# Third attention of a two-layer hybrid model: which transfers and which GpSimd work stand in the first block, and the order of the attention's phases

### What does this kernel compute?

```python
# third attention: B=1, S=1024, D=256, H=16 heads of Dh=16, X is already normalized once
def _L1_attn_a_ref(X, ln_w, ln_b, W_in, W_out):
    mu = jnp.mean(X, axis=-1, keepdims=True)
    var = jnp.mean(jnp.square(X - mu), axis=-1, keepdims=True)
    Xn = (X - mu) * jax.lax.rsqrt(var + LN_EPS) * ln_w + ln_b
    Q, K, V = jnp.split(jnp.einsum('bsd,df->bsf', Xn, W_in), 3, axis=-1)   # then split in heads
    Q, K = (_rope(Q), _rope(K))
    scores = jnp.einsum('bhqd,bhkd->bhqk', Q, K) / jnp.sqrt(jnp.float32(Dh))
    probs = jax.nn.softmax(scores, axis=-1)
    ctx = jnp.einsum('bhqk,bhkd->bhqd', probs, V)
    ctx = ctx.transpose(0, 2, 1, 3).reshape(B, S, D)
    return jnp.einsum('bsd,df->bsf', ctx, W_out) + X       # X: the kept residual

def reference(...):
    x = L0_attn_a_x
    x = x + _L0_attn_a_ref(_layernorm(x), ...)
    x = x + _L0_ffn_ref(_layernorm(x), ...)
    x = x + _L0_attn_b_ref(_layernorm(x), ...)
    x = x + _L0_ffn_ref(_layernorm(x), ...)
    x = x + _L1_attn_a_ref(_layernorm(x), ...)
    x = x + _L1_ffn_ref(_layernorm(x), ...)
    x = x + _L1_attn_b_ref(_layernorm(x), ...)
    x = x + _L1_ffn_ref(_layernorm(x), ...)
    return x
```

### Which lines change?

SyncE issues only the two stacks of group 0 in the first block; the six others and the output weights are issued by SyncE in the block of the third attention, without a wait for the stores to DRAM, which the first two stacks have waited for. GpSimd's eight `keep` instructions move into that block as well and lose their semaphore. The phases of the third attention run group by group, (0,0), (0,1), (1,0), (1,1) and so on, where they ran (0,0), (1,0), (0,1), (1,1).

```diff
-    def keep(self, pool, r, t):
-
-        nc, core = self.core.nc, self.core
-        pool.wait_ge(self.inverted, 2 * r + t // 4 + 1)
-        nc.gpsimd.tensor_scalar(core.xn[:, t, :], core.x[:, t, :], self.mv[:, t, 0:1], self.inv[:, 0, t:t + 1],
-                                ALU.subtract, ALU.mult).then_inc(self.kept, 1)
+    def keep(self, t):
+
+        core = self.core
+        core.nc.gpsimd.tensor_scalar(core.xn[:, t, :], core.x[:, t, :], self.mv[:, t, 0:1], self.inv[:, 0, t:t + 1],
+                                     ALU.subtract, ALU.mult)
...
     PHASES = [(0, 0), (1, 0), (0, 1), (1, 1), (2, 0), (3, 0), (2, 1), (3, 1)]
...
-ATT_C = Attention("c", 16, "pairs", *_all_seen())
+ATT_C = Attention("c", 16, "pairs", *_all_seen(), [(g, h) for g in range(4) for h in range(2)])
...
     def stack(self, sp, h, g, stored):
-        sp.wait_ge(self.parts_stored, 16 * stored)
+        if stored:
+            sp.wait_ge(self.parts_stored, 16 * stored)
...
         c.ones_of_keys(sp)
-        for g in range(4):
-            for h in range(2):
-                c.stack(sp, h, g, 2 * c.per_half)
-        c.load_wo(sp)
+        for h in range(2):
+            c.stack(sp, h, 0, 2 * c.per_half)
...
             self.c.take_part3(pool, n)
-        for t in range(TT):
-            norm.keep(pool, 4, t)
...
-def third_attention(core, c):
+def third_attention(core, c, norm):
...
     with core.nc.Block() as block:
+        @block.sync
+        def _(sp):
+            for g in range(1, 4):
+                for h in range(2):
+                    c.stack(sp, h, g, 0)
+            c.load_wo(sp)
+
+        @block.gpsimd
+        def _(pool):
+            for t in range(TT):
+                norm.keep(t)
+
         @block.tensor
         def _(pe):
             attend.tensor(pe, c.wait_stacked, nothing)
...
```

More of the change, by code:

```diff
@@ L195, in __init__ @@
             core.sem(f"n_{n}") for n in ("gat", "agg", "var", "root", "inv", "newt", "turn"))
-        self.normed_v, self.normed_s, self.kept = core.sem("n_normv"), core.sem("n_norms"), core.sem("n_kept")
+        self.normed_v, self.normed_s = core.sem("n_normv"), core.sem("n_norms")
         self.copied = [core.sem(f"n_copied{k}") for k in range(KC)]
@@ L353, with __init__ @@
     PHASES = [(0, 0), (1, 0), (0, 1), (1, 1), (2, 0), (3, 0), (2, 1), (3, 1)]
-    def __init__(self, tag, kv_heads, rotation, maxima, steps):
+    def __init__(self, tag, kv_heads, rotation, maxima, steps, phases=PHASES):
         self.tag, self.kv_heads, self.rotation, self.maxima, self.steps = tag, kv_heads, rotation, maxima, steps
+        self.PHASES = phases
         self.qk_heads = HEADS + kv_heads
@@ L2527, in program @@
         core.clear_semaphores()
-        third_attention(core, first.c)
+        third_attention(core, first.c, first.norm)
         normalize(core, "n6", core.x, core.xn)
```

### What did one profiled run look like?

The page is one execution under the profiler, slowest core; times in us unless marked ns, Lnnn a source line. Parts: engine busy times, 40 slices in busy tenths (PEclk is TensorE's granted clock), DMA queues, the critical chain, the costliest instruction groups (busy, mean ns, idle before and its releaser), DMA issues. The chain is left out here.

```text
span 2111.3 us, 30156 instructions
## 1 busy us (share of the span) xinstructions
PE 1867.6 (88%) x10530; PEld 1275.2 (60%) x10537; DVE 1055.8 (50%) x1790; ACT 905.3 (43%) x1897; POOL 675.9 (32%) x571
## 2 busy tenths in 40 slices
PE   5899899999996997999999980799986779999997
PEld 3333688878884555788888850133244457777776
DVE  4765444444444553444444450787633435555533
ACT  3577333333333663333333330388841135555531
POOL 4100365666651102666656633000000133223200
PEclk7799899999997999999999995699987579999998
DMA  4300344444412202543444209200005000000000
GB/s 122 89 1 1 103 113 119 117 111 108 108 42 72 66 2 68 140 105 104 109 122 117 73 3 152 32 1 1 1 0 117 0 1 2 1 2 1 1 1 20
DMA packets 139430, 123.86 MB, mean 59 GB/s; under 512 B 84769, under 2 KB 125241, under 8 KB 139161
## 3 DMA queue, kind: packets, MB, share of 16 engines
q1 hardware_dynamic: 139321, 122.41, 23.8%
HBM read 113.57 MB, written 8.65 MB: 58 GB/s over the span
## 5 line engine op out<-in xcount | busy, mean ns | idle before, releaser
L1203 DVE TENSOR_TENSOR e_inner_lo<-e_inner,e_inner_hi 128x512 fp32r<-128x512 f32 x192 | 245.5, 1279 | 402.6 <-ACT e_inner_hi L1172 402.5
L1191 POOL TENSOR_TENSOR e_wsilu<-e_silu,e_rw 128x512 f32<-128x512 f32 x192 | 261.6, 1362 | 236.0 <-ACT e_silu L1166 173.2
L1142 PE MATMUL psum<-e_x_hi,e_w_hi 128*128 128x512 f32 x768 | 305.8, 398 | 6.8 <-DVE e_inner L1211 6.8
L1142 PE MATMUL psum<-e_x_lo,e_w_hi 128*128 128x512 f32 x768 | 301.7, 393 | 0.0
L1142 PE MATMUL psum<-e_x_hi,e_w_lo 128*128 128x512 f32 x768 | 300.9, 392 | 0.0
L1166 ACT ACTIVATE e_silu<-psum 128x512 f32<-128x512 f32 x192 | 114.8, 598 | 358.4 <-PE psum L1142 358.4
L1198 POOL TENSOR_TENSOR e_w_lo<-e_raw,e_w_hi 128x384 fp32r<-128x384 f32 x180 | 220.8, 1227 | 129.9 <-ACT e_w_hi L1179 116.6
L899 DVE TENSOR_REDUCE c_mx<-psum 128x1 f32<-128x1024 f32 x128 | 151.5, 1220 | 88.8 <-PE psum L775 88.8
L1142 PEld LDWEIGHTS psum<-e_x_hi,e_w_hi 128*128 128x128 f32 x768 | 145.8, 190 | 49.1 <-DVE e_inner L1211 17.1
L1157 PE MATMUL psum<-e_inner_hi,e_w_hi 128*128 128x512 f32 x384 | 152.1, 396 | 15.2 <-DVE e_inner_lo L1203 13.2
L1142 PEld LDWEIGHTS psum<-e_x_hi,e_w_lo 128*128 128x128 f32 x768 | 145.5, 190 | 31.3
(11 more groups left out here) (327 smaller groups left out, 3311.7 us busy)
## 6 DMA issues: line engine op xcount, KB each, us to landing
e_rw<-e_rw_dram SPq DMA_DIRECT2D x60, 384.0 KB, 5.1
e_rw<-e_rw_dram SPq DMA_DIRECT2D x60, 256.0 KB, 5.4
e_raw<-in_L_ffn_w_gate SPq DMA_DIRECT2D x64, 192.0 KB, 2.6
e_raw<-in_L_ffn_w_up SPq DMA_DIRECT2D x64, 192.0 KB, 2.5
e_raw<-in_L_ffn_w_down SPq DMA_DIRECT2D x32, 384.0 KB, 3.7
e_rw<-e_rw_dram SPq DMA_DIRECT2D x68, 128.0 KB, 4.9
a_qs<-a_parts_dram SPq DMA_DIRECT2D x48, 64.0 KB, 2.3
b_qs<-b_parts_dram SPq DMA_DIRECT2D x48, 64.0 KB, 2.3
```

Source lines behind the costliest of these rows:

```text
L1142: last = nc.tensor.matmul(bank[u % 2][:], self.w[a][s][:, KC * which + k, j * P:(j + 1) * P], self.x[b][:, k, h * HALF:(h + 1) * HALF], st ...
L1191: self.core.nc.gpsimd.tensor_tensor(self.wsilu[:, u % 2, :], self.silu[:, u % 2, :], self.rw[s][:, j, h * HALF:(h + 1) * HALF], ALU.mult). ...
L1203: self.core.nc.vector.tensor_tensor(self.inner_parts[1][:, u % 3, :], self.inner[:, u % 2, :], self.inner_parts[0][:, u % 3, :], ALU.subtr ...
```

### How fast was the old version?

| what | value |
|---|---|
| time, median of 3 runs | 2114.15 us (2109.99 to 2114.82) |
| the profiled execution's own time | 2113.11 us |
| span of its trace | 2111.3 us |
| TensorE busy | 1867.6 us (88% of the span) |
| VectorE, ScalarE, GpSimd busy | 1055.8, 905.3, 675.9 us |
| mean granted TensorE clock | 0.92 of full speed |

### What did the forecast say?

The prediction took SyncE's issue queue, holding the barrier before the attention, as the bound: 2114.15 us less 31.3 for the earlier start plus 1 for slowed maxima gives 2084 us, between 2075 and 2093.

### Faster or slower?

Run time went down by 1.6%.

The changed kernel takes 2076.45 us as the median of four runs (2071.3 to 2079.57); the kernel before, beside it, 2113.19 us (2109.99 to 2114.82). The ratio is 0.9835 with a 95% interval of 0.9816 to 0.9855, so it is faster by 31 to 39 us. The profiled execution took 2074.05 us, 39.1 us less than that of before.

A forecast was written before the change was run, and what follows sets the result against it.

The forecast's parts named there:

- The mechanism: Ahead of the third attention: SyncE's issue queue holds the barrier, leaving TensorE idle for 58.03 us before its first score matmul.
- the 30 us or so that were summed up: Whole kernel: the attention starts 31.3 us earlier, with 1 us charged against it for slowed maxima.
- The barrier waits for issues: Barrier before the attention: opens 2.43 us behind SyncE's last issue ahead of it, at about 1292.7 us instead of 1327.7.
- Its time for one issue: SyncE's list of stack transfers: each issue comes 0.47 us behind the former, from (1324.84 - 1289.87) / 74.
- The landing of the first group: Attention's start: the 24th transfer lands 6.5 us after issue, at 1296.4 us, so the start is 31.3 us earlier (29.0 to 35.0).
- The residual beside the attention: Attention's start: GpSimd's eight instructions, 9.66 us, run beside the first maxima and may slow them by about 1 us.
- Later groups arrive in time: Within the attention: group 1 has landed by about 1313 us and is wanted at 1334; later groups have more time still.
- The attention carries an earlier start through: Attention to kernel end: TensorE bounds it, 15.88 of 16 us busy, so an earlier start should reach the end.
- The way to end slower: TensorE's clock at the attention: 72 us more at half clock costs some 36 us, about 2120 us; slower given 0.02.
- the time of before: Whole kernel: the unchanged kernel's time from which the forecast subtracted, 2114.15 us.

### Why was the prediction right, and where its sizes were off?

The prediction was 2084 us, between 2075 and 2093; the measured 2076.45 us lies near the lower end. The mechanism was the one named, and the gain was larger than the 30 us or so that were summed up.

**The main cause.** The attention could not start before SyncE had issued 73 more transfers, 0.47 us each, that its first phase did not need; a barrier of all engines stood behind them. Moving those issues behind the barrier shortened TensorE's idle time ahead of the first score matmul from 58.03 to 23.93 us, by 34.1 us, and the kernel by 36.7 us (2113.19 to 2076.45). With that move alone, old order of the phases and residual left in place, the kernel took 2076.75 us, at the same ratio as the whole change (0.9836 against 0.9835).

**The barrier waits for issues: right.** The prediction put the barrier's opening 2.43 us behind the end of SyncE's last issue ahead of it; SyncE's next issue came 2.29 us behind that end and GpSimd's first instruction 2.43 us. Its time for one issue was divided out wrongly, without effect: from the 24th issue to the last there are 73 steps and not 74 in 34.97 us, 0.48 us each on average and 0.47 for most. The number of issues sets the time: with the 24 of group 1 put back ahead of it, the kernel took 2088.82 us, 12.4 us more than the changed kernel, where 24 issues of 0.47 us are 11.3. That it is issues and not bytes showed when half the transfers were issued from ScalarE's queue, all still ahead of the barrier: TensorE's idle time fell to 40.58 us while the transfers moved at 119 to 123 GB/s as before.

**The landing of the first group: mis-sized.** The prediction let the first phase wait for its last transfer, the 24th, with the median landing time of all 96 transfers of the kernel before, 6.5 us, and so expected a first score matmul 31.3 us earlier. But the landing time grew along the list: in that same trace it was 3.5 us for transfers near the head, 4.4 us for the 24th and 8.7 us for the last ones. In the changed kernel the 24th landed 3.8 us after its issue, and the first score matmul came 34.1 us earlier, counted from the projection's last transposes. With the 24th's own 4.4 us the sum would have given 33.4. This 2.8 us is the largest term that missed.

**The residual beside the attention: mis-sized, by the whole term.** The prediction charged 1 us for GpSimd's eight instructions running beside VectorE's maxima. They took 9.66 us as before, and the maxima 1.18 us each as before (18.83 us for 16), so the term was nothing. With order and residual moved and the issues left in the first block, the kernel took 2109.73 us against 2109.91, ratio 1.0001 (0.9988 to 1.0014).

**Later groups arrive in time: right.** The prediction had every later group landed before its first use. The changed kernel's trace has one wait for a stack (the twelve transfers of a group's queries and keys in one half), at the start. The new order of the phases, which puts group 1 off by 16 maxima, was not needed for that: in the old order, with the issues moved, no wait for group 1 showed either.

**The attention carries an earlier start through: right.** From the first score matmul to the last turn of the sums it lasted 223.70 us before and 222.33 us after, and 223.62 us with the new order and the moved residual but all issues left in the first block. The way to end slower, a clock held at its lower level for 72 us more (a length that no row gives), did not come: the granted clock rose from 0.50 to 1.00 at 28.2 us behind the first score matmul, before at 31.3.

**What is left over.** The time fell by 2.6 us more than the idle time did (36.7 against 34.1). Of this 1.4 us lie in the attention (223.70 against 222.33) and go with the clock: some 3 us less at half speed are about 1.5 us of work, by an estimate from the two clock steps. With the issues moved alone, with order and residual alone, and with 24 issues put back, the clock rose 31 to 32 us behind the first score matmul and the attention took 223.6 to 224.0 us, so the earlier step is not shown to come from the change; what set it was not tried. The rest is not explained and lies within the noise: the interval of the ratio spans 31 to 39 us, against the 18 runs of the kernel before beside the experiments (2109.91 us) the difference is 33.5 us, and the end of the projection, ahead of anything the change touches, moved between 1264.4 and 1273.5 us from trace to trace. The miss of 7.6 us is thus made up, to within 0.2 us, of 2.8 for the landing, 1.0 for the residual, 1.0 for the time of before (2114.15 taken, 2113.19 measured beside the changed kernel) and these 2.6.

### What carries over to other kernels?

A barrier or a block's end behind a list of transfers costs the issue time of the whole list, even when the first work behind it needs only the head: count the issues ahead of it and move those that the first phase does not need into the next block, on an engine that has nothing to do there. A second issuing queue is the smaller remedy: it took 14.4 us off where the move alone, measured beside it, took 33.2, because all issues stayed ahead of the barrier, half on each queue, and the transfers moved no faster. When a landing time is taken from a trace, take it from the transfer that is waited for and not from the whole list: in one list 64 KB transfers landed in 3.5 us near the head and in 8.7 us at the end.

### What did the runs show of the hardware?

Not expected was how close the second limit lay behind the first. One queue issued a 64 KB transfer each 0.47 us, which would be 139 GB/s, but with one queue the transfers moved at 120 to 132 GB/s, differing from trace to trace, and their landing times grew along the list, in the kernel before from 3.5 to 8.7 us. With two queues issuing at twice that rate, the rate of the bytes stayed at 119 to 123 GB/s, the landing times rose to a median of 18.5 and a maximum of 27.3 us, and some 20 us after the first issue the issues themselves slowed on both queues, from 0.45 to as much as 1.82 us: 14 of the 21 transfers of stacks issued from there on took over 0.6 us. With one queue at most three issues behind the first two were that long. That a full queue held them back fits these numbers, but was not tried by itself.
